# Half a spectrum in packed slots: the transform of the real maps of a fused two-layer convolution kernel

**Profile.** How to read it: one execution, slowest core, us unless ns; L and a number is a source line. 1 busy time by engine, 2 the same in 40 slices (tenths; PEclk the granted TensorE clock), 3 DMA queues, 4 the chain that set the end, 5 groups by cost and what they waited for, 6 DMA issues and landing times.

```text
span 4968.7 us, 107018 instructions
## 1 busy us (share of the span) xinstructions
PE 4360.4 (88%) x31816; PEld 3041.2 (61%) x31816; DVE 2919.8 (59%) x5667; ACT 2603.8 (52%) x4329; POOL 1470.2 (30%) x1416
## 2 busy tenths in 40 slices
PE   8789988899888998899988999889998899888963
PEld 4676557665676656766567555675566665666641
DVE  5772479524795257942679336882368724687233
ACT  5664456544565455653556445565356544565410
POOL 1435113350143402434033430325212251133500
PEclk9899999999999999999999999999998999999975
DMA  5369539994499845998469974799647996399938
GB/s 163 119 217 331 197 105 317 315 328 170 130 320 318 294 172 153 320 323 289 147 188 315 330 240 154 231 311 331 218 146 246 309 335 209 119 288 323 328 106 283
DMA packets 872687, 1209.74 MB, mean 243 GB/s; under 512 B 122734, under 2 KB 519583, under 8 KB 872384
## 3 DMA queue, kind: packets, MB, share of 16 engines
q1 hardware_dynamic: 823232, 1167.98, 70.4%
q0 software_dynamic: 49152, 37.87, 3.6%
HBM read 689.64 MB, written 478.15 MB: 235 GB/s over the span
## 4 chain that ended last, share of the span: by engine, by line
PE 58%; DVE 13%; issue 12%; DMA 6%; ACT 4%; SPq 3%; POOL 2%; DVEq 1%; ACTq 0%; POOLq 0%
PE ps L1292 19%; PE ps L1302 9%; PE ps L1239 6%; PE ps L1151 6%; DMA conv_out<-work 4%; PE ps L1135 3%; DVE work L865 3%; PE ps L1120 2%; ACT side L564 2%; PE ps L1158 2%; PE ps L1140 2%; DVE work L870 2%; DVE yst L890 2%; PE ps L1324 1%; DVE work L713 1%
## 5 line engine op out<-in xcount | busy, mean ns | idle before, releaser
L1239 PE MATMUL ps<-work,arena 128*128 128x384 f16 x3072 | 1071.7, 349 | 111.2 <-DVE work L870 72.7
L922 DVE SCALAR_TENSOR_TENSOR yst<-ps,xr 128x512 f32<-128x512 f32 x512 | 329.9, 686 | 1055.9 <-PE ps L1292 1004.9
L1239 PE MATMUL ps<-work,side 128*128 128x224 f16 x3072 | 828.7, 270 | 89.5 <-ACT side L564 89.5
L467 POOL DMA_DIRECT2D ends<-arena x384 | 209.1, 547 | 2290.1 <-DVE arena L722 1360.8
L1292 PE MATMUL ps<-work,pwh 128*128 128x512 f16 x3072 | 755.3, 383 | 68.1 <-issue 65.6
L591 ACT COPY work<-ps 128x384 f32<-128x384 f32 x1024 | 483.1, 488 | 574.8 <-PE ps L1239 371.1
L1239 PE MATMUL ps<-work,ends 128*128 128x192 f16 x3072 | 784.1, 255 | 0.0
L865 DVE TENSOR_TENSOR work<-work,k_mask 128x2304 f16<-128x2304 f16 x512 | 692.4, 1352 | 4.9 <-PE ps L1239 1.2
L1239 PEld LDWEIGHTS ps<-work,arena 128*128 (+1 forms) x3072 | 445.9, 145 | 235.8 <-issue 207.3
L502 POOL TENSOR_TENSOR work<-work 128x1536 f16<-128x1536 f32 x128 | 396.8, 3100 | 648.0 <-ACT work L616 648.0
L1292 PEld LDWEIGHTS ps<-work,pwh 128*128 128x128 f16 x3072 | 302.5, 104 | 381.9 <-issue 83.7
(11 more groups left out here) (184 smaller groups left out, 6945.9 us busy)
## 6 DMA issues: line engine op xcount, KB each, us to landing
xr<-in_x SPq DMA_DIRECT2D x512, 512.0 KB, 7.3
conv_out<-work SPq DMA_DIRECT2D x1024, 192.0 KB, 4.1
block_out<-yst SPq DMA_DIRECT2D x256, 512.0 KB, 5.8
xr<-block_out SPq DMA_DIRECT2D x256, 512.0 KB, 5.6
out<-yst SPq DMA_DIRECT2D x256, 512.0 KB, 4.2
arena<-conv_out SPq DMA_DIRECT2D x128, 768.0 KB, 8.1
work<-conv_out SPq DMA_DIRECT2D x120, 768.0 KB, 7.9
work<-in_onehot SPq DMA_DIRECT2D x64, 720.0 KB, 4.1
```

The source lines that it names most:

```text
L922: ins = V.scalar_tensor_tensor(out=yst[g][:, h, :], in0=ps[2 * g + h][:, :], scalar=1.0 / (PW1_SCALE * PW_SCALE), in1=xr[s][:, h, :], op0= ...
L1239: return T.matmul(out, lhs, rhs, start=start, stop=stop, skip_group_check=True)
```

**Old kernel.**

| what | value |
|---|---|
| time, median of three | 4974.69 us |
| profiled execution | 4970.51 us, span 4968.7 us |
| TensorE busy | 4360.4 us (88% of the span) |
| VectorE busy | 2919.8 us (59%) |
| ScalarE busy | 2603.8 us (52%) |
| GpSimd busy | 1470.2 us (30%) |
| chain that ended last, by engine | PE 58%, DVE 13%, issue 12%, DMA 6%, ACT 4% |
| HBM traffic | 689.64 MB read, 478.15 MB written |
| mean granted clock of TensorE | 0.936 |

**Task.**

```python
x_proj = jnp.einsum('bchw,mc->bmhw', x, w_in)              # 16 real maps per image
f = jnp.fft.fftshift(jnp.fft.fft2(x_proj, norm='ortho'), axes=(-2, -1))
mag = jnp.abs(f)
weighted = mag.mean(axis=1) * high_mask                     # mean over the 16 maps
hist = segment_sum(weighted, bin_idx, num_segments=180)     # 180 bins of angle, per image
peak_angles = peaks_of(smooth(hist))                        # two angles per image
gain = where(near_a_peak & high_mask, 1.2, where(high_mask, 0.8, 1.0))
x_enh = jnp.fft.ifft2(jnp.fft.ifftshift(f * gain), norm='ortho').real
return x + jnp.einsum('bmhw,cm->bchw', x_enh, w_out)
```

**Patch.** The maps are real, so the spectrum at (-v, -u) is the conjugate of that at (v, u). The forward table keeps 65 cosine columns and 63 sine columns, packed in 128 slots. The first transform step then makes 128 columns for a map in place of 256. The second makes, in the same 128 slots, the sums C and S from which the real parts and imaginary parts follow by mirroring; the two edge columns (0 and 64) get their sine part by a matmul of 32 columns. The magnitudes are taken for 65 columns, the one-hot table has the mirrored bins added (65 columns, 5 pieces of 13). The gain is the mean of the gain at a column and at its mirror image, and VectorE builds the mirrored operand while it applies it. The inverse does 128 columns for each of its first matmuls in place of 256, and one matmul for each map in its last step in place of two. In the instruction streams, the histogram takes 10 chunks of A in place of 16, the search for peaks follows at once, and the last step of the inverse waits for the columns of its own group in place of those of all groups. Below is its core, ScalarE first, then VectorE, then TensorE.

```diff
-OHU = 16
-NOH = P // OHU
+UH = P // 2 + 1
+OHU = 13
+NOH = UH // OHU
+HB = 2 * NOH
+WORK5 = 2 * 16 * NBINS
...
+                if onehots:
+                    for c in range(HB + 2):
+                        load_x(n, 0, c // 4, c % 4)
+                        if c % 2 == 0 and c < HB:
+                            load_onehot(n, c // 2)
+                with sp.Fori((HB + 2) // 4 if onehots else 0, J4) as j:
+                    for s in range(4):
...
             def phase_e1(n):
-                for g in range(0, 8, 2):
+                for g in range(0, 4, 2):
                     act.wait_ge(l_pe, n * LP + (g + 1))
-                    S.copy(flat(f1[:, 2 * g:2 * g + 2, :]), ps[g % 4][:, :]).then_inc(l_act, 1)
-                for g in range(4):
-                    act.wait_ge(l_pe, n * LP + (9 + 2 * g))
-                    S.copy(flat(f2[:, 0, 4 * g:4 * g + 4, :]), ps[4 + g % 2][:, :]).then_inc(l_act, 1)
+                    S.copy(flat(f1[:, 4 * g:4 * g + 4, :]), ps[g][:, :]).then_inc(l_act, 1)
+                for g in range(0, 4, 2):
+                    act.wait_ge(l_pe, n * LP + (5 + g))
+                    S.copy(flat(f2[:, 0, 4 * g:4 * g + 4, :]), ps[4 + g][:, :]).then_inc(l_act, 1)
...
             def magnitudes(n):
-                act.wait_ge(l_act, n * LA + 8)
-                act.wait_ge(l_pe, n * LP + 16)
+                act.wait_ge(l_act, n * LA + 4)
+                act.wait_ge(l_dve, n * LD + 4)
+                act.wait_ge(l_pe, n * LP + 9)
                 S.activation(mag_a, flat(f2[:, 0, :, :]), ACT.Square).then_inc(l_act, 1)
-                act.wait_ge(l_dve, n * LD + 10)
-                S.activation(mag_b, mag_a, ACT.Sqrt).then_inc(l_act, 1)
+                act.wait_ge(l_dve, n * LD + 8)
+                S.activation(flat(mag_b), flat(mag_b), ACT.Sqrt).then_inc(l_act, 1)
...
             def phase_e1(n):
                 done[0] = 0
-                for g in range(1, 8, 2):
+                for g in range(1, 4, 2):
                     dve.wait_ge(l_pe, n * LP + (g + 1))
-                    st(n, V.tensor_copy(flat(f1[:, 2 * g:2 * g + 2, :]), ps[g % 4][:, :]))
-                for g in range(4):
-                    dve.wait_ge(l_pe, n * LP + (10 + 2 * g))
-                    st(n, V.tensor_copy(flat(f2[:, 1, 4 * g:4 * g + 4, :]), ps[6 + g % 2][:, :]))
+                    st(n, V.tensor_copy(flat(f1[:, 4 * g:4 * g + 4, :]), ps[g][:, :]))
+                for g in range(1, 4, 2):
+                    dve.wait_ge(l_pe, n * LP + (5 + g))
+                    st(n, V.tensor_copy(flat(f2[:, 0, 4 * g:4 * g + 4, :]), ps[4 + g][:, :]))
+                dve.wait_ge(l_pe, n * LP + 9)
+                st(n, V.tensor_copy(f2[:, 1, :, 0:P:P // 2], ps[4][:, 0:2 * M].rearrange("p (m e) -> p m e", m=M)))
 
             def magnitudes(n):
-                done[0] = 8
-                dve.wait_ge(l_dve, n * LD + 8)
-                dve.wait_ge(l_pe, n * LP + 16)
-                link(n, V.tensor_tensor(mag_b, flat(f2[:, 1, :, :]), flat(f2[:, 1, :, :]), ALU.mult))
-                dve.wait_ge(l_act, n * LA + 9)
-                link(n, V.tensor_tensor(mag_a, mag_a, mag_b, ALU.add))
-                dve.wait_ge(l_act, n * LA + 10)
-                link(n, V.tensor_reduce(mag[:, :], mag_b.rearrange("p (m u) -> p u m", m=M), AX.X, ALU.add))
-                link(n, V.tensor_tensor(magm[:, :], mag[:, :], k["high16"][:], ALU.mult))
+                done[0] = 5
+                ends_m, edge = mag_b[:, :, 0:UH:P // 2], f2[:, 1, :, 0:P:P // 2]
+                squares = mag_a.rearrange("p (m c) -> p m c", m=M)
+                dve.wait_ge(l_dve, n * LD + 5)
+                link(n, V.tensor_tensor(ends_m, edge, edge, ALU.mult))
+                dve.wait_ge(l_act, n * LA + 5)
+                link(n, V.tensor_tensor(ends_m, ends_m, squares[:, :, 0:UH:P // 2], ALU.add))
+                link(n, V.tensor_tensor(mag_b[:, :, 1:UH - 1], squares[:, :, 1:UH - 1], squares[:, :, UH:P], ALU.add))
+                dve.wait_ge(l_act, n * LA + 6)
+                link(n, V.tensor_reduce(mag, mag_b.rearrange("p m u -> p u m"), AX.X, ALU.add))
+                link(n, V.tensor_tensor(magm, mag, k["high16"][:], ALU.mult))
...
             def gain_map(n):
+
                 link(n, V.tensor_tensor(gn[:, 2, :], gn[:, 0, :], gn[:, 1, :], ALU.max))
-                link(n, V.tensor_tensor(gn[:, 3, :], gn[:, 2, :], k["gain_d"][:], ALU.mult))
-                link(n, V.tensor_tensor(gain[:, :], gn[:, 3, :], k["gain_lo"][:], ALU.add))
+                link(n, V.tensor_tensor(gn[:, 3, 0:UH], gn[:, 2, 0:UH], gn[:, 2, UH:2 * UH], ALU.add))
+                link(n, V.tensor_tensor(gn[:, 3, 0:UH], gn[:, 3, 0:UH], k["gain_d"][:], ALU.mult))
+                link(n, V.tensor_tensor(gain[:, 0:UH], gn[:, 3, 0:UH], k["gain_lo"][:], ALU.add))
+                link(n, V.tensor_copy(gain[:, UH:P], gain[:, 1:UH - 1]))
...
             def apply_gain(n, q):
 
-                maps = f2[:, :, q * (M // 4):(q + 1) * (M // 4), :]
-                st(n, V.tensor_tensor(maps, maps, gain[:, :].unsqueeze(1).unsqueeze(1).to_broadcast([P, 2, M // 4, P]),
-                                      ALU.mult))
+                inner, rest = slice(1, UH - 1), slice(UH, P)
+
+                def over_maps(g, m):
+                    return g.unsqueeze(1).to_broadcast([P, m, g.shape[1]])
+
+                if q == 0:
+                    edge = f2[:, 1, :, 0:P:P // 2]
+                    st(n, V.tensor_tensor(edge, edge, over_maps(gain[:, 0:UH:P // 2], M), ALU.mult))
+                a, b = (f2[:, i, q * (M // 4):(q + 1) * (M // 4), :] for i in range(2))
+                st(n, V.tensor_tensor(b[:, :, rest], a[:, :, inner], over_maps(gain[:, inner], M // 4), ALU.mult))
+                link(n, V.scalar_tensor_tensor(out=b[:, :, inner], in0=a[:, :, rest], scalar=-1.0,
+                                               in1=over_maps(gain[:, inner], M // 4), op0=ALU.mult, op1=ALU.mult))
+                st(n, V.tensor_tensor(a, a, over_maps(gain[:, :], M // 4), ALU.mult))
...
             def phase_e1(n):
 
                 pe.wait_ge(xp_out, n * NCH + (NCH + C2))
-                for g in range(8):
-                    if g >= 4:
-                        pe.wait_ge(l_dve if g % 2 else l_act, n * (LD if g % 2 else LA) + ((g - 4) // 2 + 1))
-                    for i in range(2):
-                        mm = T.matmul(ps[g % 4][:, i * 2 * P:(i + 1) * 2 * P], xproj[:, 2 * g + i, :], k["dft_fwd"][:],
-                                      start=True, stop=True)
+                for g in range(4):
+                    for i in range(4):
+                        mm = T.matmul(ps[g][:, i * P:(i + 1) * P], xproj[:, 4 * g + i, :], k["dft_fwd"][:], start=True, stop=True)
                     mm.then_inc(l_pe, 1)
-                pe.wait_ge(l_act, n * LA + 4)
-                pe.wait_ge(l_dve, n * LD + 4)
+
+                cos, sin = k["inv_cs"][:, 0:P], k["inv_cs"][:, P:2 * P]
                 for g in range(4):
-                    re, im = (f1[:, 4 * g:4 * g + 4, r * P:(r + 1) * P] for r in range(2))
-                    if g >= 2:
-                        pe.wait_ge(l_act, n * LA + (5 + g - 2))
-                    T.matmul(ps[4 + g % 2][:, :], k["inv_cs"][:, 0:P], re, start=True, stop=False)
-                    T.matmul(ps[4 + g % 2][:, :], k["inv_cs"][:, P:2 * P], im, start=False, stop=True).then_inc(l_pe, 1)
-                    if g >= 2:
-                        pe.wait_ge(l_dve, n * LD + (5 + g - 2))
-                    T.matmul(ps[6 + g % 2][:, :], k["inv_cs"][:, 0:P], im, start=True, stop=False)
-                    T.matmul(ps[6 + g % 2][:, :], k["inv_nsc"][:, 0:P], re, start=False, stop=True).then_inc(l_pe, 1)
+                    pe.wait_ge(l_dve if g % 2 else l_act, n * (LD if g % 2 else LA) + (g // 2 + 1))
+                    maps = f1[:, 4 * g:4 * g + 4, :]
+                    out = ps[4 + g][:, :].rearrange("p (m c) -> p m c", m=4)
+                    T.matmul(out, cos, maps, start=True, stop=False, skip_group_check=True)
+                    T.matmul(out[:, :, 1:UH - 1], sin, maps[:, :, UH:P], start=False, stop=False, skip_group_check=True)
+                    T.matmul(out[:, :, UH:P], k["neg_s"][:], maps[:, :, 1:UH - 1], start=False, stop=True,
+                             skip_group_check=True).then_inc(l_pe, 1)
+                pe.wait_ge(l_act, n * LA + 3)
+                T.matmul(ps[4][:, 0:2 * M], sin, f1[:, :, 0:P:P // 2], start=True, stop=True).then_inc(l_pe, 1)
...
             def columns_back(n, g):
 
-                pe.wait_ge(l_dve, n * LD + (66 + g // 2))
+                pe.wait_ge(l_dve, n * LD + (66 + 3 * (g + 1)))
                 pe.sem_inc(passed["pe"], 1)
-                if g >= 4:
-                    pe.wait_ge(l_act, n * LA + (11 + g - 4))
-                for i in range(2):
-                    m = 2 * g + i
```

(145 more changed lines are left out.)

11 lines of the change are left out of this document (6 added, 5 removed).

**Estimate beforehand.** One poorly overlapped chain per image was taken as the bound: forward transform, magnitudes, histogram matmuls, end of inverse. 26 us an image, 182 for seven, plus 39 in the last, make 221; less 16 back gives 4770 us, range 4725 to 4825.

**After the run.** Change in run time: -4.0%.

The kernel after takes 4769.1 us (median of four runs, 4765.58 to 4777.3) against 4971.64 us for the kernel before beside it (4966.65 to 4976.42): a ratio of 0.9595, 95% interval 0.9578 to 0.9612. The profiled executions have spans of 4968.7 and 4763.8 us, 204.9 us apart.

What follows compares the result with a forecast made beforehand.

Steps and rivals of the forecast that it cites:

- the give-back of 16 us: Whole run: small VectorE operations added in the gain, and next input landing after the shorter transform ends, cost 16 us.
- Forward transform: Start of each image's chain: 24.2 us, nearly all TensorE, becomes about 14 as columns halve; 10 us saved an image.
- Magnitudes: Before the histogram: TensorE's 6.1 us wait an image shrinks as 2048-element operations halve, ScalarE's square stays; 4 us saved.
- Histogram: TensorE's 128 histogram matmuls, 13.3 us an image, become 65; 6 us saved an image.
- The inverse: ScalarE's last column copies to first Toeplitz product, 13.5 us: row matmuls halve, may start earlier; column matmuls halve; 6 saved.
- More gain operations: In the gain, whose chunks have little room: more small VectorE operations, counted within the 16 us set against the savings.
- The stalls of 3 us in each of four chunks an image: Slower case: loads hide the forward gain, added gain operations and strided operands stall chunks; 5010 us, chance of slower 0.03.
- The last image: Chain runs alone, 71.7 us from first histogram piece to store: 25 us off there, 14 ahead of it, 39 together.

**Why the prediction came out as it did.**

4770 us was forecast and 4769.1 measured. Most of the sum's terms were right in mechanism and near in size; one step was mis-sized, and the one for what is given back had a wrong cause. That the total came within 1 us is luck in part: over seven images the forward transform, the magnitudes and the histogram gave some 20 us more than forecast, and the inverse 17.5 less.

- **The main cause: serial work of each image that nothing hides became shorter.** The seven images that have another behind them lost 24.05 us of their 602.84 on average, against 26 less the give-back of 16 us over the whole run (about 2 an image) that were forecast. Stages C and D stayed at 393 us an image, so the difference is all in the chain of forward transform, magnitudes, histogram and inverse. Runs that changed one part alone put 68 us on the forward transform and 45 on the histogram; the shares of the magnitudes and of the inverse are read from marks in the two traces.
- **Forward transform, 10 us an image forecast, as TensorE's columns halve.** Its own length fell by 11.5 us (24.6 to 13.1, means of seven), and 9.4 remain up to stage A's first matmul. That TensorE's columns make this length is shown: with its matmuls issued twice (all but one of 32 columns) and nothing else changed, it took 23.8 us and the kernel 4837.0 us, 68 above the kernel after.
- **Magnitudes, 4 us an image forecast from a TensorE wait of 6.1, 5.1 measured.** The wait fell from 49.0 to 10.9 us in all. The 6.1 is a mean over eight images: the last one waited 12.3 us, the other seven 5.2 on average, and of these seven waits 2.6 us in all are left. What is left of the stretch is TensorE's own two chunks of stage A. TensorE had stood idle for 5.1 us before them, and up to 4024.20 us the granted clock is 0.50, the 1.2 GHz level; from 4017.80 to 4027.80 us it is 0.64 on average, in the kernel before 0.76 over the like stretch, in which TensorE also waited, as the windows of the two kernels show (before, then after: length; busy time and count of TensorE, its weight loads, VectorE, ScalarE and GpSimd; then the granted clock, DMA share and GB/s):

```profile
4173.70:4188.40 14.70, 9.11 (x62) 5.23 (x62) 11.25 (x10) 10.92 (x21) 0.00 (x0) 0.76 0.12 36
```

```profile
4017.80:4027.80 10.00, 9.44 (x63) 5.29 (x63) 7.75 (x16) 8.47 (x16) 0.00 (x0) 0.64 0.24 75
```

- **Histogram, 6 us forecast, 6.3 measured** up to the end of stage A. Put into the kernel before by itself it gave 5.3 us an image and 12.1 in the last image, and took 45 us off the kernel.
- **The inverse, 6 us forecast: the step that was mis-sized, 3.5 measured.** The prediction took it that the row matmuls (the last step of the inverse) would halve and could start ahead of ScalarE's last column copies. They did halve, and half of them ran early, at 4158.70 us beside the last of those copies and 13 us before ScalarE took their results. But two PSUM banks serve four groups, and the third group waits for VectorE's subtraction of the first, which stands behind all of VectorE's stage B. The wait rose from 60.8 us on ScalarE's copies to 109.7 us on VectorE. With four banks in place of two the stretch fell by another 3.6 us an image and the kernel to 4745.1 us, so the missing part lay in that wait. The 13.5 us that the prediction read up to the first Toeplitz product end at VectorE's first table operation (4352.71 us in the kernel before); TensorE's first Toeplitz matmul came at 4356.88.
- **16 us given back, to late input and more gain operations: the size was near, the cause was another.** The gap between transform and stage A grew by 2.1 us an image on average, about 15 us in all: nothing in the first image, 2.3 to 2.7 in each of the six others. It is not the input: issued 13.9 us ahead of its use, it changed nothing (4770.6 us), and ScalarE's own wait for it takes 0.02 us. It is ScalarE's jump to the head of its image loop. In the kernel before that jump came when the loads had passed (0.04 MB moved between 4168 and 4174 us), and took 2.5 to 2.8 us; the shorter transform moves it into the loads, where it takes 5.1 to 5.4. With the loads held back it took 2.4 to 2.6 us. The Trainium skill says in "Runtime: NRT & Kernel Launch", section "Instruction fetch mechanics", that a taken branch whose target lies outside the two pages held forces a DMA fetch before execution goes on; by that rule the jump needs a transfer of its own, and the traces agree: packets of the instruction queues stand in the gap, alone where it is short, and where it is long in 9 us with 3.45 MB of loads. That the fetch waits among the loads is inferred from this and not shown packet by packet. The held-back loads then came late, and that kernel took 4769.1 us, so no gain was had from it. In the kernel after the second input landed only at 4015.98 us, so a short jump by itself would soon have met the late input that the prediction named.
- **More gain operations** cost VectorE 1.2 us an image for the products over whole maps (38.8 us before; 22.1 + 13.3 + 13.3 after, in eight images), but no time: the stretch that holds them shrank by 6.3 us, more than the 5.3 that the histogram's part alone gave it. The stalls of 3 us in each of four chunks an image, by which 5010 us was named as the way to a slower kernel, did not come; how 5010 was added up from them was not said.
- **The last image**: 14 us up to the histogram and 25 from there on were forecast, 16.1 and 20.3 measured.

**What to carry to other kernels.**

Work that stands between two long stages and overlaps with neither counts in full, and a busy share tells nothing of it: here TensorE was 88% busy before the change, and the gain was found mark by mark along the chain, with each term read from one image's timeline and multiplied. When a wait ends sooner, look at what the same buffer waits for next: a halved step whose banks are freed by an engine that is still at other work gives back part of what it gained, and here two more banks were worth 24 us. A profile names the last thing that arrived; a gap behind a loop's branch can be the jump itself, and moving the suspected load ahead, then holding all other loads back, tells the two apart.

**What the runs showed of the hardware.**

ScalarE's jump back in a loop over a long body took 2.4 to 2.8 us with few transfers under way (7 GB/s from 4168 to 4174 us in the kernel before) and 5.1 to 5.7 us amid loads (in the kernel after they kept the DMA engines at 99.4%, 388 GB/s, from 4009 to 4018 us). When the loads were held back in the kernel after, ScalarE's code was the same, and its jump went from 5.1 to 5.4 us down to 2.4 to 2.6. The profile put one and the same gap down to the input's DMA in one run (4.92 us) and to "issue" in another (4.90 us).
